# A mixture-of-experts loop with tokens two bundles ahead, down projections two behind, two banks for the turned hidden rows, and reordered last bundles

## The diff under test

The three loops of the expert part (TensorE, ScalarE, VectorE) are written out as a sequence. In the middle, iteration n runs tokens n, gates n-2, down n-5, hidden n-3. The turned hidden rows go to the banks `outp` and `gen` in turn. The first and the last bundles have orders of their own. ScalarE's and VectorE's bodies keep their instructions and are only called in the new order.

```diff
             def hidden(n):
                 pe.wait_ge(hid_ready, n + 1)
-                if n >= 1:
-                    pe.wait_ge(ht_free, n)
+                if n >= 2:
+                    pe.wait_ge(ht_free, n - 1)
                 for j, _ in enumerate(BUNDLES[n]):
-                    last = nc.tensor.transpose(outp[0:FF, j * P:(j + 1) * P], hid[:, n % 2, j, :], identf[:, :])
+                    last = nc.tensor.transpose((outp, gen)[n % 2][0:FF, j * P:(j + 1) * P], hid[:, n % 2, j, :], identf[:, :])
                 last.then_inc(ht_full, 1)
...
-            for n in range(NB + 3):
-                if n < NB:
-                    tokens_in(n)
-                if 0 <= n - 1 < NB:
-                    gate_up(n - 1)
-                if 0 <= n - 3 < NB:
-                    down(n - 3)
-                if 0 <= n - 2 < NB:
-                    hidden(n - 2)
+            tokens_in(0)
+            tokens_in(1)
+            gate_up(0)
+            tokens_in(2)
+            gate_up(1)
+            hidden(0)
+            tokens_in(3)
+            gate_up(2)
+            down(0)
+            hidden(1)
+            tokens_in(4)
+            tokens_in(5)
+            gate_up(3)
+            hidden(2)
+            for n in range(6, NB - 1):
+                tokens_in(n)
+                gate_up(n - 2)
+                down(n - 5)
+                hidden(n - 3)
+            tokens_in(NB - 1)
+            down(NB - 6)
+            hidden(NB - 4)
+            gate_up(NB - 3)
+            down(NB - 5)
+            down(NB - 4)
+            gate_up(NB - 2)
+            hidden(NB - 3)
+            gate_up(NB - 1)
+            down(NB - 3)
+            hidden(NB - 2)
+            hidden(NB - 1)
+            down(NB - 2)
+            down(NB - 1)
...
+            gate_silu(0)
+            gate_silu(1)
+            gate_silu(2)
+            weighted_rows(0)
+            gate_silu(3)
+            for n in range(6, NB - 1):
+                gate_silu(n - 2)
+                weighted_rows(n - 5)
+            weighted_rows(NB - 6)
+            gate_silu(NB - 3)
+            weighted_rows(NB - 5)
+            weighted_rows(NB - 4)
+            gate_silu(NB - 2)
+            gate_silu(NB - 1)
+            weighted_rows(NB - 3)
+            weighted_rows(NB - 2)
+            weighted_rows(NB - 1)
...
-                    v.tensor_copy(hidT[0:FF, n % 2, 0:k].rearrange("p j s -> p (j s)"), outp[0:FF, 0:k * P]).then_inc(ht_free, 1)
...
+                v.tensor_copy(hidT[0:FF, n % 2, 0:k].rearrange("p j s -> p (j s)"), (outp, gen)[n % 2][0:FF, 0:k * P]).then_inc(ht_free, 1)
...
+            def slot_numbers(n):
+                for p in BUNDLES[n]:
+                    if p % PPG == 1:
+                        slot_meta(p // PPG)
+                if n == NB - 6:
                     last_tokens()
+                if NB - 6 <= n < NB - 6 + NQ:
+                    one_hot(n - NB + 6)
...
+            for n in range(6, NB - 1):
+                copy_tokens(n)
+                gate_product(n - 2)
+                copy_hidden(n - 3)
+                slot_numbers(n)
+            copy_hidden(NB - 4)
+            copy_tokens(NB - 1)
+            gate_product(NB - 3)
+            slot_numbers(NB - 1)
+            copy_hidden(NB - 3)
+            gate_product(NB - 2)
+            gate_product(NB - 1)
+            copy_hidden(NB - 2)
+            copy_hidden(NB - 1)
```

More of the change, by code:

```diff
@@ L913, in _ @@
                 slot_half(sc, g, 1)
[L914 to L937, removed]
@@ new lines, in gate_silu @@
+            def gate_silu(n):
+                k = len(BUNDLES[n])
+                sc.wait_ge(gu_full, n + 1)
+                if n >= 2:
+                    sc.wait_ge(hid_ready, n - 1)
+                gates = unit[:, 1, (n % 2) * 512:(n % 2) * 512 + k * E].rearrange("p (j w) -> p j w", j=k)
+                act_fn(act[:, n % 2, 0:k, :], gates[:, :, 0:FF], ACT.Silu).then_inc(act_ready, 1)
+                for g in range(NX, NSM):
+                    if HOME[PPG * (g - NX + 1) - 1] == n:
+                        sc.wait_ge(xt_full, n + 1)
+                        sc.wait_ge(index_ready, g - NX + 1)
+                        slot_half(sc, g, 0)
+                        slot_half(sc, g, 1)
@@ new lines, in weighted_rows @@
+            def weighted_rows(n):
+                sc.wait_ge(y_full, n + 1)
+                for j, q in enumerate(BUNDLES[n]):
+                    if q >= NY:
+                        sc.wait_ge(scattered[q % NY], 16 * (q // NY))
+                    sc.wait_ge(index_ready, q // PPG + 1)
+                    at = (n % 2) * 512 + j * E
+                    act_fn(yrow[:, q % NY, :], proj[:, at:at + E], ACT.Copy, scale=wslot[:, q:q + 1]).then_inc(y_free, 1)
+            gate_silu(0)
+            gate_silu(1)
@@ L1509, in _ @@
             shared_add(1)
[L1510 to L1533, removed]
-                    v.tensor_copy(hidT[0:FF, n % 2, 0:k].rearrange("p j s -> p (j s)"), outp[0:FF, 0:k * P]).then_inc(ht_free, 1)
[L1535 to L1539, removed]
-                    last_tokens()
-                if NB - 6 <= m < NB - 6 + NQ:
-                    one_hot(m - NB + 6)
@@ new lines, in copy_tokens @@
+            def copy_tokens(n):
+                k = len(BUNDLES[n])
+                ve.wait_ge(xt_full, n + 1)
+                if n >= 2:
+                    ve.wait_ge(gu_full, n - 1)
+                if n == 0:
+                    ve.wait_ge(moe_pads, 1)
+                v.tensor_copy(xgT[:, n % 2, 0:k].rearrange("p j c (e s) -> p (j c e) s", e=2)[:, :, 0:CAP],
+                              unit[:, 0, (n % 2) * 512:(n % 2) * 512 + k * E].rearrange("p (a s) -> p a s", a=4 * k)[:, :, 0:CAP]).then_inc(xt_free, 1)
@@ new lines, in gate_product, with copy_hidden @@
+            def gate_product(n):
+                k = len(BUNDLES[n])
+                ve.wait_ge(act_ready, n + 1)
+                if n >= 2:
+                    ve.wait_ge(ht_full, n - 1)
+                gates = unit[:, 1, (n % 2) * 512:(n % 2) * 512 + k * E].rearrange("p (j w) -> p j w", j=k)
+                v.tensor_tensor(hid[:, n % 2, 0:k, :], act[:, n % 2, 0:k, :], gates[:, :, FF:2 * FF], ALU.mult).then_inc(hid_ready, 1)
+            def copy_hidden(n):
+                k = len(BUNDLES[n])
+                ve.wait_ge(ht_full, n + 1)
+                if n >= 2:
+                    ve.wait_ge(y_full, n - 1)
+                v.tensor_copy(hidT[0:FF, n % 2, 0:k].rearrange("p j s -> p (j s)"), (outp, gen)[n % 2][0:FF, 0:k * P]).then_inc(ht_free, 1)
@@ new lines, in slot_numbers @@
+            def slot_numbers(n):
[3 more added lines that the diff above has]
+                if n == NB - 6:
+                    last_tokens()
+                if NB - 6 <= n < NB - 6 + NQ:
+                    one_hot(n - NB + 6)
+            copy_tokens(0)
+            slot_numbers(0)
+            copy_tokens(1)
+            gate_product(0)
+            slot_numbers(1)
+            copy_tokens(2)
+            gate_product(1)
@@ new lines, in _ @@
+            copy_hidden(0)
+            slot_numbers(2)
+            copy_tokens(3)
+            gate_product(2)
+            copy_hidden(1)
+            slot_numbers(3)
+            copy_tokens(4)
+            slot_numbers(4)
+            copy_tokens(5)
+            gate_product(3)
+            copy_hidden(2)
+            slot_numbers(5)
+            for n in range(6, NB - 1):
[3 more added lines that the diff above has]
+                slot_numbers(n)
```

## What the kernel has to compute

```python
E, K, H, F = (64, 6, 256, 96)          # experts, chosen per token, width, hidden width
CAP = 2 * (2 * 128 * K // E)           # 48 slots per expert
def _routed_moe(x, topk_w, topk_ids, w_gate, w_up, w_down):
    flat_e = topk_ids.reshape(-1)
    order = jnp.argsort(flat_e)
    se = flat_e[order]
    pos = jnp.arange(Tn * K) - jnp.searchsorted(se, se, side='left')
    tok = order // K
    valid = pos < CAP
    slot = jnp.where(valid, pos, CAP)
    buf = jnp.zeros((E, CAP + 1, H), x.dtype).at[se, slot].set(x[tok])[:, :CAP]
    h = jax.nn.silu(jnp.einsum('ech,ehf->ecf', buf, w_gate)) * jnp.einsum('ech,ehf->ecf', buf, w_up)
    out = jnp.einsum('ecf,efh->ech', h, w_down)
    gathered = out[se, jnp.minimum(pos, CAP - 1)] * valid.astype(x.dtype)[:, None]
    w = topk_w.reshape(-1)[order].astype(x.dtype)[:, None]
    return jax.ops.segment_sum(gathered * w, tok, num_segments=Tn)
...
y = _routed_moe(x, topk_w, topk_ids, w_gate, w_up, w_down)
shared = jax.nn.silu(x @ ws_gate) * (x @ ws_up) @ ws_down
return (y + shared).reshape(orig_shape)
```

## Baseline

| | us |
|---|---|
| median of 3 runs | 288.55 (288.46 to 290.34) |
| the profiled execution | 288.21 |
| its span in the trace | 286.4 |
| TensorE busy | 220.3 (77%) |
| VectorE busy | 208.7 (73%) |
| GpSimd busy | 134.9 (47%) |
| ScalarE busy | 97.4 (34%) |
| mean granted TensorE clock | 0.883 |

### Its profile

One profiled execution on the slowest core, in us unless ns is written; L12 is line 12 of the kernel. 1 busy time (PEld: TensorE's weight loads), 2 busy tenths in 40 slices (PEclk: granted clock), 3 DMA queues, 4 the chain that ended last, 5 costly groups with the idle time before them and its releaser, 6 DMA issues.

```text
span 286.4 us, 5216 instructions
## 1 busy us (share of the span) xinstructions
PE 220.3 (77%) x1825; PEld 166.5 (58%) x1825; DVE 208.7 (73%) x664; ACT 97.4 (34%) x156; POOL 134.9 (47%) x186
## 2 busy tenths in 40 slices
PE   8687089696989978989945384059599999998990
PEld 3476067585777757767734263033367767765880
DVE  3399999999999968988876837850435544851796
ACT  2346252242543556346772010221003334343000
POOL 7400585955160240226777778677102656672000
PEclk9799759799999999999995557558869999999998
DMA  6702979899098999902302999998678999932995
GB/s 206 220 0 51 116 106 124 151 129 155 3 126 163 403 378 340 346 15 85 128 28 76 324 311 299 303 282 189 161 169 198 265 264 227 290 113 99 382 392 176
DMA packets 37018, 55.78 MB, mean 195 GB/s; under 512 B 6588, under 2 KB 26918, under 8 KB 36992
## 3 DMA queue, kind: packets, MB, share of 16 engines
q1 hardware_dynamic: 31744, 47.75, 65.4%
q10 hardware_dynamic: 832, 3.54, 5.4%
q0 software_dynamic: 4416, 4.15, 5.0%
HBM read 32.93 MB, written 25.17 MB: 203 GB/s over the span
## 4 chain that ended last, share of the span: by engine, by line
PE 36%; DVE 12%; POOL 11%; issue 7%; DMA 6%; ACT 4%; POOLq 0%; ACTq 0%; SPq 0%; DVEq 0%
POOL slot_rows L1080 9%; PE unit L691 8%; PE proj L710 4%; PE unit L498 3%; PE unit L677 3%; PE unit L500 2%; PE outp L511 2%; DMA arena<-expert_rows 2%; DVE arena L1548 2%; DMA arena<-slot_rows 2%; PE unit L486 2%; PE unit L499 2%; PE outp L700 2%; ACT arena L860 1%; PE gen L592 1%
## 5 line engine op out<-in xcount | busy, mean ns | idle before, releaser
L1080 POOL DMA_INDIRECT slot_rows<-rows,arena x48 | 48.6, 1012 | 17.0 <-issue 12.5
L1100 POOL DMA_INDIRECT expert_rows<-arena x28 | 28.0, 1000 | 30.7 <-ACT arena L937 26.1
L860 ACT ACTIVATE arena<-unit 128x1024 f32<-128x1024 f32 x24 | 24.6, 1024 | 31.0 <-PE unit L500 30.8
L1139 DVE MAX8 arena<-arena 128x8 f32<-128x256 f32 x80 | 30.3, 414 | 3.0 <-ACT arena L777 3.0
L1253 DVE TENSOR_REDUCE arena<-unit 128x4 f32<-128x1024 f32 (+1 forms) x24 | 29.1, 1216 | 3.8 <-PE unit L487 3.5
L1144 DVE MATCH_REPLACE8 arena<-arena 128x256 f32<-128x256 f32 x72 | 29.0, 409 | 0.0
L500 PE MATMUL unit<-arena 128*128 128x256 bf16 (+1 forms) x128 | 28.7, 244 | 0.0
L499 PE MATMUL unit<-arena,identb 128*128 128x128 bf16 x128 | 25.5, 220 | 0.0
L498 PE MATMUL unit<-arena 96*128 96x128 bf16 (+1 forms) x96 | 21.7, 247 | 0.2 <-ACT arena L860 0.2
L487 PE MATMUL unit<-arena,identb 128*128 128x128 bf16 x128 | 20.6, 224 | 0.0
L486 PE MATMUL unit<-arena 96*128 96x128 bf16 (+1 forms) x96 | 16.3, 254 | 4.9 <-DVE arena L1253 4.9
(11 more groups left out here) (243 smaller groups left out, 556.8 us busy)
## 6 DMA issues: line engine op xcount, KB each, us to landing
ring<-in_w_gu SPq DMA_DIRECT2D x16, 384.0 KB, 7.6
expert_rows<-blank SPq DMA_DIRECT2D x8, 768.0 KB, 10.0
arena<-in_w_gu SPq DMA_DIRECT2D x16, 384.0 KB, 11.6
arena<-expert_rows SPq DMA_DIRECT2D x7, 768.0 KB, 9.3
slot_rows<-blank SPq DMA_DIRECT2D x1, 4608.0 KB, 16.4
arena<-slot_rows ACTq DMA_DIRECT2D x11, 288.0 KB, 9.0
arena<-ring_dn SPq DMA_DIRECT2D x24, 128.0 KB, 4.8
ring_dn<-in_w_dn SPq DMA_DIRECT2D x16, 192.0 KB, 8.0
```

Of the source, the lines that this page charges most:

```text
L860: act_fn(prob[:, n, :], unit_at((key, b)), ACT.Exp, scale=D ** -0.5).then_inc(unit_free((key, b)), 1)
L1080: pool.indirect_dma_start(out=slot_dram, out_offset=bass.IndirectOffsetOnAxis(ap=place[:, t, k:k + 1], axis=0), in_=rows[:, t, :], in_offs ...
L1100: pool.indirect_dma_start(out=z_dram, out_offset=bass.IndirectOffsetOnAxis(ap=rowi[:, p:p + 1], axis=0), in_=yrow[:, p % NY, :], in_offset ...
L1139: last[i] = mark(v.max(best[:, i, :], simS[:, t + i, :] if r == 0 else work[:, i, :]))
```

## Expected

TensorE was taken to pace the middle and GpSimd's 28 scatters the end: 288.55 + 1.6 (late scatters) + 0.3 (VectorE's slot group wait) = 290.4 us, 8 in 10 between 288.8 and 292.2.

## Timing with the edit

Run time went up by 0.78%.

The changed kernel takes 290.56 us (median of 25 runs), the kernel before 288.46 us (median of 25). The ratio is 1.0078, with a 95% interval of 1.0056 to 1.0101: slower by 2.25 us (288.46 x 0.0078), between 1.6 and 2.9 us. The medians are over all 25 runs, the ratio over the fast ones alone, within 1.5% of the fastest of their kernel, which is why it isn't quite the quotient of the two medians.

What follows compares the result with a forecast made beforehand.

Steps and rivals of the forecast that it cites:

- The middle keeps its pace: Middle of the expert loop, TensorE: same four pieces in the same order, so the period stays 3.10 us per bundle.
- The scatter of pair 20 moves by what is put ahead of its down: Down of pairs 20 and 21 gets 2.46 us more ahead; its scatter moves from 249.63 to about 252.1.
- VectorE waits for the last slot group: VectorE reaches the last slot group's read about 3.5 us earlier and sits there; 0.3 us added.
- From pair 20 to 27 GpSimd is the limit: Late scatters: seven steps of 1.28 us put the last at 261.05 instead of 259.47, 1.6 us later.
- The reordered last bundles bring nothing: End of the loop: taking bundle 16's gates away saves 0.73 us of TensorE time, which the full scatter queue swallows.
- The way to a faster kernel that I had named: Steady period hides about 0.2 us of bank waits per bundle, 14 bundles, ending near 286.5 us; faster by over 1%: 0.07.

## Review

### Why the prediction was right

The main cause: the change puts down, and with it the output rows, one bundle further behind the gates. The rows of pair 20 then reach GpSimd 3.01 us later, and GpSimd, which needs 1.28 us for each scatter, makes up only 0.88 us of that by pair 27; the whole tail of the kernel hangs on this last scatter. Taking only this step into the kernel before, down three bundles behind the gates instead of two, cost 0.66% (0.29% to 1.03%), where the whole change costs 0.78%, and 1.68 of the 2.13 us by which the last scatter moved, counted from the first full gates piece of the loop. The other 0.45 us come from the scatter of pair 20, which starts 0.77 us later than with down's lag alone (0.22 us of one more token piece, 0.48 us of a wait for VectorE), less 0.32 us by which the seven steps after it are shorter, 8.96 us against 9.28.

- **The middle keeps its pace.** I held that the same four TensorE pieces in the same order take the same 3.1 us for each bundle, whatever bank and lead. They do: 1.45, 0.87, 0.35 and 0.44 us end to end after as before. The second bank and the longer lead take away no wait, as there was none.
- **The scatter of pair 20 moves by what is put ahead of its down.** I counted two token pieces, one gates piece and one hidden piece, 2.46 us. It moved by 3.01 us; of the other 0.55 us, 0.48 is TensorE's wait for VectorE, the next point. With down's lag alone the count was 2.24 us and the trace shows 2.24.
- **VectorE waits for the last slot group.** I held that it would get there about 3.5 us earlier than before and wait, and added 0.3 us. It got there 3.67 us earlier, counted from the first full gates piece, and waited 3.17 us, and TensorE 0.48 us behind it. The term was right in kind and 0.2 us small; its size was a guess that I had not worked out, so that it came near is luck. I had also put the read before the landing. It came just behind it: VectorE read the group at 30.32 us without a wait, and where it had to wait, the group was there at 29.82 us (after the change) and 29.90 us (with down's lag alone). This wait is not the main cause: with that work two iterations later it was gone and the scatter of pair 20 came 0.54 us earlier, but the last scatter did not (48.40 against 48.35 us), as VectorE's one-hot matrices now ran beside the scatters of pairs 20 and 22 and the seven steps took 0.59 us more.
- **From pair 20 to 27 GpSimd is the limit.** I forecast seven steps of 1.28 us without a pause, and the trace shows 8.96 us. Before, this stretch took 9.84 us: one scatter of 1.52 us, one of 1.05 and a short wait for the rows of pair 24. That slack gave back 0.88 of the 3.01 us and leaves 2.13. Leaving out two scatters shows it from the other side: it moved the last one by 2.57 us after the change and by 0.33 us before it, and the two kernels then took the same time (0.9974 and 0.9973 of the kernel before, with intervals of 0.4% either way).
- **The reordered last bundles bring nothing.** I forecast that the 0.73 us of TensorE time saved ahead of the down of pairs 26 and 27 would vanish in the queue. It did: the rows of pair 27 were ready 44.60 us after the first full gates piece, even 0.11 us earlier than before the change, and then lay 3.75 us until GpSimd came to them, against 1.51 us before. So the late end comes from the scatters of pairs 20 to 25 ahead in the queue, and not from the last rows.

The sum was 1.6 us for the late scatters and 0.3 us for VectorE's wait, 1.9 us; the trace gives 2.13 and the timed runs 2.25 (1.6 to 2.9). The way to a faster kernel that I had named, 0.2 us of bank waits hidden in every bundle, did not come true: the bundle took 3.10 us with one bank and with two. That down's lag is what counts, and not the lead of the tokens, was shown with down brought back one bundle and the slot group's work later: the last scatter came 1.51 us earlier, at 46.84 us, and the time was 0.39% above the kernel before (0.05% to 0.73%) instead of 0.78%. Against the kernel with the slot group's work later and down left where the change has it, one edit away, the step shows too: 0.39% instead of 1.22% (0.63% to 1.81%) above the kernel before, and the last scatter 1.56 us earlier. Bringing down back without moving the slot group's work gained nothing (1.0075). In its trace down stood 1.83 us behind VectorE's wait, TensorE then ran 2.8 us at a granted clock of 0.53, and a slot group at the start of the loop held it 0.73 us.

How the remaining 0.39% of the kernel with down brought back and the slot group's work later divides was not settled: the trace shows 0.62 us (0.2%), which lies in the interval of 0.05% to 0.73%.

### What to carry to other kernels

Before making a software pipeline deeper, look whether the pacing engine waits at all. Here TensorE didn't, and the added lag only moved the last stage's work towards the end. If that stage feeds a queue with a fixed cost for each item (here 1.28 us a scatter, against 1.55 us of TensorE for each pair), look at how far the queue can catch up before the last item. And when one engine's program is shifted against the loads it waits for, find every wait that had just enough time before: VectorE's read of the last slot group had, by the counts above, about 0.4 to 0.5 us to spare (an estimate from three traces), and it held up TensorE in one form of the loop by 1.83 us.

### What the runs showed of the hardware

VectorE's one-hot comparison (128x1024 fp32 out of and into SBUF) and GpSimd's scatters seem to hold each other up. In the five traces of the loop that I compared (before, after, down's lag alone, slot work later, and slot work later with down one bundle earlier) every scatter from 236 us on that took over 1.0 us ran beside or at the edge of such a comparison, and took 1.04 to 1.52 us instead of 0.97. The comparison itself took 0.74 to 0.80 us, and 1.00 or 1.01 us in some cases. No run took the comparisons out, so that one slows the other is read from the times alone. Not every overlap costs: beside the first comparison of the kernel before a scatter took its usual 0.98 us. The timeline of VectorE before, the first three comparisons of the loop, and of GpSimd, the scatter beside the first of them:

```profile
244.63 0.80 DVE L1486 TENSOR_SCALAR arena<-adj,slot_token 128x1024 f32<-128x1024 f32 x1
...
247.01 1.01 DVE L1486 TENSOR_SCALAR arena<-adj,slot_token 128x1024 f32<-128x1024 f32 x1
...
249.57 0.74 DVE L1486 TENSOR_SCALAR arena<-adj,slot_token 128x1024 f32<-128x1024 f32 x1
```

```profile
244.69 0.98 POOL L1100 DMA_INDIRECT expert_rows<-arena  x1 [0.31 <-issue]
```

The Trainium skill (SBUF — State Buffer, section "SBUF: two separate sides") describes a port pair that VectorE in a 2-port mode and GpSimd take in turn, each blocking the other for a whole instruction. The scatter of pair 20 before, which started 0.06 us into the comparison at 249.57 us and took 1.52 us, 0.55 longer than alone, would fit that. The one at 244.69, which started 0.06 us into the first comparison and took no longer than alone, doesn't. Which mode the comparison ran in no trace shows.

The granted clock fell after a wait within the loop: in the trace of the changed kernel with down one bundle earlier TensorE was busy 2.23 of 4 us, and in the stretch from 248.2 to 251.0 us the granted clock was 0.53, close to the lower of its two levels (1.2 GHz of 2.4), in which a gates piece took 2.75 us instead of 1.52. In this one trace a wait of 1.83 us was followed by another 1.2 us of loss in that piece. After the change itself TensorE's wait was 0.48 us, and the granted clock from 212 to 262 us stayed at 1.00.
